# First residual, LN2 sums and dt's rest moved to TensorE and ScalarE; one C product moved from GpSimd to VectorE

## The edit

- The first residual: TensorE opens each output projection bank with `ident` times the rows of the input, and ScalarE copies the bank to `x1`, with its sum over the row by the accumulator (job F); VectorE added before.
- LN2's sums: ScalarE takes the square of the centred row with an accumulated sum (job P) instead of VectorE's statistics. For the last chunk both stay as they were.
- The rest of dt (what the rounded type lost): TensorE subtracts the rounded tile in the bank by a negative identity, ScalarE reads it out (job C1).
- `center` is gone; ScalarE makes its values in job R, and the square too. The Newton step is then four operations on GpSimd.
- Step 14's second C pair goes from GpSimd to VectorE: 11 of 16 are left there.
- All side tables are arranged anew (VectorE's is shown as an example), and the pass before the first chunk has one of its own.

```diff
 DVE_SIDE = [
-    "N0 pre, N1 pre |  |  | ",
-    " |  |  | Y3 post",
+    " |  | N0 pre | N1 pre",
+    " |  | K0 late, Y3 post | ",
     " |  |  | ",
-    "K0 late, F0 post |  |  | ",
-    " | F1 post | F2 post | S0 main",
-    "F3 post | P0 post |  | Y0 main",
-    " |  | P1 post | ",
-    " |  | S1 main | ",
-    "C0 pre |  | K1 late | ",
+    " |  |  | ",
+    " |  | S0 main | ",
+    " |  |  | Y0 main",
+    " |  |  | ",
+    " |  |  | S1 main",
+    " |  | K1 late | ",
     " |  |  | Y1 main",
-    " |  | H0 post, H1 post | S2 main, H2 post",
-    "H3 post, H4 post | H5 post |  | H6 post",
-    "K2 late | H7 post | H8 post | H9 post",
-    " | M0 post | M1 post | Y2 main",
-    " |  | K3 late | S3 main",
+    " |  | H0 post | H1 post, S2 main, H2 post",
+    "H3 post | H4 post | H5 post | H6 post",
+    "H7 post, K2 late | H8 post | H9 post | M0 post",
+    " | M1 post | K3 late | Y2 main",
+    "S3 main |  |  | ",
     " |  |  | ",
 ]
 
 
...
-POOL_STEPS = [s for s in range(STEPS) if s % KG < 3]
+POOL_STEPS = [s for s in range(STEPS) if s % KG < 3 and s != 14]
...
-        NEWTON_STEPS = 5
+        ln2_mean, dt_rest = sem("ln2_mean"), sem("dt_rest")
+        NEWTON_STEPS = 4
...
-        def center(eng, g, i, q):
-
-            var, mv, ve, nw, part, halved = ((ln1_var, mv1, ve1, nw1, ln1_part, ln1_halved) if i == 1
-                                             else (ln2_var, mv2, ve2, nw2, ln2_part, ln2_halved))
-            eng.wait_ge(part, 2 * (q + 1))
-            g.tensor_tensor(ve[:], mv[:, :, 1], consts[:, 0], ALU.add).then_inc(var, 1)
-            g.tensor_tensor(nw[:, 4], mv[:, :, 0], consts[:, 3], ALU.mult)
-            eng.wait_ge(var, q + 1)
-            g.tensor_tensor(nw[:, 3], ve[:], consts[:, 1], ALU.mult).then_inc(halved, 1)
-
         def newton(eng, g, i, q):
 
             rs, nt, nw, root, steps, halved = ((rs1, nt1, nw1, ln1_root, ln1_newton, ln1_halved) if i == 1
-                                                else (rs2, nt2, nw2, ln2_root, ln2_newton, ln2_halved))
-            eng.wait_ge(root, 2 * (q + 1))
-            g.tensor_tensor(nw[:, 0], rs[:], rs[:], ALU.mult).then_inc(steps, 1)
+                                               else (rs2, nt2, nw2, ln2_root, ln2_newton, ln2_halved))
+            eng.wait_ge(halved, q + 1)
+            eng.wait_ge(root, 3 * (q + 1))
+            g.tensor_tensor(nw[:, 1], nw[:, 0], nw[:, 3], ALU.mult).then_inc(steps, 1)
             eng.wait_ge(steps, NEWTON_STEPS * q + 1)
-            eng.wait_ge(halved, q + 1)
-            g.tensor_tensor(nw[:, 1], nw[:, 0], nw[:, 3], ALU.mult).then_inc(steps, 1)
+            g.tensor_tensor(nw[:, 2], nw[:, 1], consts[:, 1], ALU.add).then_inc(steps, 1)
             eng.wait_ge(steps, NEWTON_STEPS * q + 2)
-            g.tensor_tensor(nw[:, 2], nw[:, 1], consts[:, 2], ALU.add).then_inc(steps, 1)
+            g.tensor_tensor(rs[:], rs[:], nw[:, 2], ALU.mult).then_inc(steps, 1)
             eng.wait_ge(steps, NEWTON_STEPS * q + 3)
-            g.tensor_tensor(rs[:], rs[:], nw[:, 2], ALU.mult).then_inc(steps, 1)
-            eng.wait_ge(steps, NEWTON_STEPS * q + 4)
             g.tensor_tensor(nt[:], nw[:, 4], rs[:], ALU.mult).then_inc(steps, 1)
 
...
+                if letter == "C" and i == 1:
+
+                    if isinstance(c, int) and c < 0:
+                        pe.wait_ge(weights_split, 1)
+                    pe.wait_ge(dt_hi, q + 1)
+                    pe.matmul(banks[used("C0", c, AHEAD[when])[0]][:], neg_id[:], dt_st[:], start=False, stop=True,
+                              skip_group_check=True).then_inc(dt_rest, 1)
+                    return
...
+                    if not is_last(q):
+                        if i == 0:
+                            pe.wait_ge(xr_loaded, 16 * (q + 1))
+                        pe.matmul(ps[:, cols], ident[:], xr[:, i, :], start=True, stop=False)
                     pe.wait_ge(gated_ready, M * q + ks[-1] + 1)
                     for k in ks:
-                        pe.matmul(ps[:, cols], gated[odd][:, k, i * P:(i + 1) * P], w_out_sb[:, k, :], start=k == 0 and not (is_last(q) and i % 2), stop=False,
-                                  skip_group_check=is_last(q))
+                        pe.matmul(ps[:, cols], gated[odd][:, k, i * P:(i + 1) * P], w_out_sb[:, k, :],
+                                  start=k == 0 and is_last(q) and i % 2 == 0, stop=False, skip_group_check=is_last(q))
...
+                elif letter == "F":
+
+                    at_least(act, out_stored[i], 16 * (q - 1))
+                    ps, free = wait_filled(act, job[:2], c, when)
+                    nc.scalar.activation(x1[odd][:, i, :], ps[:, 0:D], ACT.Identity, accum_out=sum2[:, i:i + 1]).then_inc(free, 1)
+                elif letter == "P":
+                    if i == 0:
+                        wait_read(act, c, when, "F", range(TT))
+                        nc.scalar.mul(nw2[:, 4], sum2[:], -1.0 / D).then_inc(ln2_mean, 1)
+                    else:
+                        if i == 1:
+                            act.wait_ge(ln2_mean, q + 1)
+                        for t in (2 * i - 2, 2 * i - 1):
+                            last = nc.scalar.activation(xr[:, t, :], x1[odd][:, t, :], ACT.Square, bias=nw2[:, 4, t:t + 1],
+                                                        accum_out=sq2[:, t:t + 1])
+                        last.then_inc(ln2_var, 1)
+                elif letter == "C" and i == 1:
+                    act.wait_ge(dt_rest, q + 1)
+                    b, _ = used("C0", c, AHEAD[when])
+                    nc.scalar.activation(dt_st[64:128], banks[b][64:128], ACT.Identity,
+                                         bias=b_x_sb[64:128, 0:1]).then_inc(freed[b], 1)
...
-                    ve, rs, var, root = (ve1, rs1, ln1_var, ln1_root) if i == 1 else (ve2, rs2, ln2_var, ln2_root)
-                    act.wait_ge(var, q + 1)
-                    nc.scalar.activation(rs[:], ve[:], ACT.Ln).then_inc(root, 1)
-                    act.wait_ge(root, 2 * q + 1)
+                    mv, rs, nw, root, halved = (mv1, rs1, nw1, ln1_root, ln1_halved) if i == 1 else (mv2, rs2, nw2, ln2_root, ln2_halved)
+                    var, over = mv[:, :, 1], 1.0
+                    if i == 1:
+                        act.wait_ge(ln1_part, 2 * (q + 1))
+                    elif is_last(q):
+                        act.wait_ge(ln2_part, 2)
+                    else:
+                        act.wait_ge(ln2_var, 2 * (q + 1))
+                        var, over = sq2[:], 1.0 / D
+                    if i == 1 or is_last(q):
+                        nc.scalar.mul(nw[:, 4], mv[:, :, 0], -1.0)
+                    nc.scalar.activation(nw[:, 3], var, ACT.Identity, scale=-0.5 * over, bias=consts[:, 2, 0:1]).then_inc(halved, 1)
+                    nc.scalar.activation(rs[:], var, ACT.Ln, scale=over, bias=consts[:, 0, 0:1]).then_inc(root, 1)
+                    act.wait_ge(root, 3 * q + 1)
                     nc.scalar.activation(rs[:], rs[:], ACT.Exp, scale=-0.5).then_inc(root, 1)
+                    act.wait_ge(root, 3 * q + 2)
+                    nc.scalar.activation(nw[:, 0], rs[:], ACT.Square).then_inc(root, 1)
...
-                elif letter == "C":
-                    dve.wait_ge(dt_hi, q + 1)
-                    b, _ = used(job[:2], c, AHEAD[when])
-                    v.scalar_tensor_tensor(out=dt_st[64:128], in0=banks[b][64:128], scalar=b_x_sb[64:128, 0:1],
-                                           in1=dt_st[64:128].bitcast(F32), op0=ALU.add,
-                                           op1=ALU.subtract).then_inc(freed[b], 1)
+                    stats(i, x1[odd], st2, mv2, ln2_part, 0)
...
+                        v.tensor_scalar(neg_id[:], ident[:], -1.0, None, ALU.mult)
```

More of the change, by code:

```diff
@@ L51 @@
 PE_SIDE = [
[16 rows of a table removed]
+    "T1 late | S2 late, J3 late",
+    "K0 late | S3 late, T2 late",
+    " | A0 pre, F0 post",
+    "F1 post, F2 post, A1 pre | E0 main, F3 post, B0 pre",
+    " | T3 late",
+    "J4 late, B1 pre | B2 pre, B3 pre, S4 late",
+    "E1 main | ",
+    "J5 late, C0 pre | ",
+    "C1 pre, K1 late, D0 pre | S5 late",
+    "T4 late, E2 main | T5 late, D1 pre, G0 post, G1 post",
+    " | H0 post",
+    "J6 late, J7 late, S6 late | ",
+    "K2 late, S7 late | T6 late, E3 main",
+    "T7 late, I0 post | K3 late",
+    "J0 post, D2 pre | D3 pre, S0 post, J1 post",
+    "J2 post, S1 post | T0 post",
 ]
 ACT_SIDE = [
[16 rows of a table removed]
[16 rows of a table added]
 ]
 DVE_SIDE = [
[2 rows of a table removed]
[2 rows of a table added]
     " |  |  | ",
[12 rows of a table removed]
[12 rows of a table added]
     " |  |  | ",
@@ L111 @@
 POOL_SIDE = [
-    "A1 pre, O1 pre",
     "",
+    "O1 pre",
     "",
@@ L117 @@
     "",
-    "A2 post",
+    "",
     "O2 post",
@@ L139 @@
     "",
+    "K2 late",
     "",
@@ L142 @@
     "",
-    "K2 late",
     "",
@@ L146 @@
     "K3 late",
-    "",
 ]
 PE_LAST = [
[L152 to L167, removed]
+    "T1 late | J3 late",
```

(77 more changed lines are left out.)

## What the kernel has to compute

```python
x = L0_attn_u                                  # (4, 2048, 256), f32
x = x + ssm(layernorm(x))                      # D_INNER 512, D_STATE 16, DT_RANK 16
x = x + ffn(layernorm(x))                      # F 1024, 4 experts, top 2, LoRA of rank 4

def ssm(u):
    x, z = split(u @ W_in.T + b_in)
    dbc = x @ W_x.T + b_x                      # dt's 16 columns, B's 16, C's 16
    delta = softplus(dbc[..., :16] @ W_dt.T + b_dt)
    # for each of 2048 time steps, for each of 512 channels and 16 states
    h = h * exp(delta * A) + x * delta * B
    y = sum_n(h * C) + x * D
    return (y * z * sigmoid(z)) @ W_out.T + b_out

def layernorm(x):                              # no weights
    return (x - mean(x)) / sqrt(var(x) + 1e-5)

def ffn(x):
    w = top 2 of softmax(x @ Wg.T + bg)
    return sum_e(w[e] * (relu(x @ Wi.T + lora_e(x)) @ Wo.T))
```

## Where the time went without the edit

| what | value |
|---|---|
| median of 3 | 1965.87 us (1964.99 to 1971.97) |
| the profiled execution | 1968.13 us, span 1966.3 us |
| TensorE busy | 1628.6 us (83%) |
| VectorE busy | 1823.1 us (93%) |
| ScalarE busy | 1431.6 us (73%) |
| GpSimd busy | 1791.7 us (91%) |
| DMA, mean | 119 GB/s |
| TensorE's granted clock, mean | 0.933 |

### Profiler output for the unedited kernel

How to read it: one execution, slowest core, us unless ns; L and a number is a source line. 1 busy time by engine, 2 the same in 40 slices (tenths; PEclk the granted TensorE clock), 3 DMA queues, 4 the chain that set the end, 5 groups by cost and what they waited for, 6 DMA issues and landing times.

```text
span 1966.3 us, 25727 instructions
## 1 busy us (share of the span) xinstructions
PE 1628.6 (83%) x6816; PEld 808.6 (41%) x6816; DVE 1823.1 (93%) x2246; ACT 1431.6 (73%) x2755; POOL 1791.7 (91%) x780
## 2 busy tenths in 40 slices
PE   3364779898898989889898988889898898988899
PEld 1111224444443444444344444444444444444456
DVE  2799999999999999999999999999999999999951
ACT  3566767877787777878777787877778787777643
POOL 1899999999999999999999999999999999999920
PEclk8666879999899999989999999999999999999999
DMA  4646553544646365464636536463643646265200
GB/s 167 142 112 155 119 138 90 142 123 92 161 111 155 91 152 123 96 151 112 161 84 149 126 92 152 112 165 79 158 118 94 148 111 166 68 156 118 58 14 19
DMA packets 146761, 234.92 MB, mean 119 GB/s; under 512 B 22064, under 2 KB 46896, under 8 KB 146096
## 3 DMA queue, kind: packets, MB, share of 16 engines
q1 hardware_dynamic: 146608, 233.18, 48.7%
HBM read 190.11 MB, written 42.99 MB: 119 GB/s over the span
## 4 chain that ended last, share of the span: by engine, by line
DVE 32%; POOL 23%; issue 17%; PE 17%; ACT 5%; DMA 1%; DVEq 0%; SPq 0%; POOLq 0%; ACTq 0%
POOL hs L1344 14%; DVE decay L1286 13%; DVE hs L1276 8%; DVE hs L1286 7%; POOL hs L1356 6%; PE bank L910 4%; PE bank L932 4%; ACT decay L1089 2%; PE y_ps L946 2%; POOL e_dt L1334 1%; DVE st L1146 1%; POOL z_dt L1323 1%; PE bank L894 1%; PE bank L914 1%; PE bank L884 1%
## 5 line engine op out<-in xcount | busy, mean ns | idle before, releaser
L1344 POOL TENSOR_TENSOR hs<-dx_rep,b_rep 128x2048 f32<-128x2048 f32 x256 | 1161.8, 4541 | 13.4 <-issue 11.1
L1286 DVE TENSOR_TENSOR_SCAN decay<-decay,state,hs 128x512 f32<-128x512 f32 x640 | 796.2, 1277 | 34.2 <-ACT decay L1089 27.4
L1089 ACT ACTIVATE decay<-dt_rep,a_sb 128x512 f32<-128x512 f32 x1024 | 690.0, 685 | 28.7 <-DMA dt_rep<-rep_scratch 10.3
L1286 DVE TENSOR_TENSOR_SCAN hs<-decay,state,hs 128x512 f32<-128x512 f32 x384 | 487.3, 1269 | 4.3 <-ACT decay L1089 3.7
L1356 POOL TENSOR_TENSOR hs<-hs,c_rep 128x1024 f32<-128x1024 f32 x192 | 453.6, 2362 | 6.3 <-ACT state L1103 6.3
L1276 DVE TENSOR_TENSOR hs<-decay,c_rep 128x1024 f32<-128x1024 f32 x320 | 385.1, 1204 | 0.0
L946 PE MATMUL y_ps<-hs,nsum 128*32 128x512 f32 x2048 | 290.3, 641 | 48.8 <-POOL hs L1356 30.6
L910 PE MATMUL bank<-w_i_sb,x_t 128*128 128x512 f32 x484 | 273.5, 693 | 28.9 <-DVE silu L1174 25.5
L868 PE MATMUL bank<-xn_t,w_in_sb 128*128 128x512 f32 x512 | 258.5, 635 | 14.5 <-ACT x_t L996 4.9
L1103 ACT COPY state<-decay 128x2 f32<-128x2 f32 x320 | 51.0, 159 | 266.8 <-DVE hs L1276 260.1
L932 PE MATMUL bank<-w_o_sb,r_t 128*128 128x256 f32 x944 | 224.1, 392 | 2.6 <-ACT r_t L1074 1.8
(11 more groups left out here) (163 smaller groups left out, 1747.7 us busy)
## 6 DMA issues: line engine op xcount, KB each, us to landing
dx_rep<-rep_scratch SPq DMA_DIRECT2D x256, 256.0 KB, 4.7
dt_rep<-rep_scratch SPq DMA_DIRECT2D x256, 256.0 KB, 7.6
b_rep<-bc_scratch SPq DMA_DIRECT2D x256, 64.0 KB, 3.9
rep_scratch<-z_dt SPq DMA_DIRECT2D x64, 256.0 KB, 2.5
rep_scratch<-e_dt SPq DMA_DIRECT2D x64, 256.0 KB, 2.7
c_rep<-bc_scratch SPq DMA_DIRECT2D x256, 64.0 KB, 2.6
xin<-in_u SPq DMA_DIRECT2D x16, 512.0 KB, 4.2
xr<-in_u SPq DMA_DIRECT2D x16, 512.0 KB, 4.3
```

What stands on the lines that cost most here:

```text
L1089: nc.scalar.activation(decay[:, j, :], dt_rep[m % 2][:, j, :], ACT.Exp, scale=a_sb[:, J * s + j:J * s + j + 1]).then_inc(decay_ready, 1)
L1286: v.tensor_tensor_scan(hs[s % 4][:, j, :] if kept else decay[:, j, :], decay[:, j, :], hs[s % 4][:, j, :], state[:, b, n:n + 1], ALU.mult, ...
L1344: nc.gpsimd.tensor_tensor(hs[s % 4][:], dx_rep[m % 2][:], b_rep[:, k, :].unsqueeze(1).to_broadcast([P, J, T]), ALU.mult).then_inc(input_re ...
```

## On the chip

The edit saved 2.4% of the run time.

| kernel | median | against the kernel before, with 95% interval |
|---|---|---|
| before | 1965.43 us | |
| changed | 1917.42 us (1916.74 to 1923.79, 4 runs) | 0.9756 [0.9727, 0.9786] |

The changed kernel is 48 us faster. The two profiled executions took 1968.13 us and 1923.79 us, so the traces show 44 us of it; the one of the changed kernel was the longest of its four, the others took 1916.74 to 1917.42 us.

What follows compares the result with a forecast made beforehand. VectorE and GpSimd were taken to pace the kernel together, VectorE staying the pacer. 3.2 us saved minus 0.7 charged is 2.5 us a chunk, times 16 gives 40: 1965.9 minus 40 is 1926 us, range 1908 to 1950.

Steps and rivals of the forecast that it cites:

- VectorE's saving sets the gain: VectorE, each of 16 passes: 4.7 us leave, a 1.205 us C product comes, net 3.5, taken as 3.2 us.
- What leaves both VectorE and GpSimd shortens each pass: Steady stretch: VectorE busy 118.42 and GpSimd 116.42 of 120 us pace together; work leaving both shortens each of 16 passes.
- The only charge: ScalarE and TensorE, fuller but not full, feed the scans in order; later decay tiles or banks cost 0.7 us a chunk.
- A late bank or decay tile on ScalarE makes it slower: ScalarE's added work delays decay tiles or banks; VectorE waits say 4 us a chunk, ending at 1979 us; slower 0.06.
- the way to the other side: Strongest opposing case: VectorE waits more for ScalarE than the 3.2 us gained, ending at 1979 us; slower 0.06.
- GpSimd has more taken off, so VectorE stays the pacer: Per chunk GpSimd loses some 4.3 us including a 2.37 us C product; VectorE, with less taken off, stays the pacer.
- ScalarE's added busy time: ScalarE, per chunk: four copies, four squares, a half tile and small operations add 6.5 us, 93 to about 99 of 120.

## Review

### Why the prediction's time was right and some of its steps were not

The main cause: VectorE was relieved of 46 us of work, and at the same time the side jobs were set in an order in which that relief does not turn into waits. Neither did it alone. The same operations in the old order, ScalarE's new jobs where VectorE's had stood, took 1989.1 us, 24 us more than the kernel before; the changed kernel with 50.5 us of idle work put on VectorE took 1962.9 us, about the time of before (1965.4); both together took 1917.4 us.

**"VectorE's saving sets the gain": the size was right, in part by luck.** The forecast was 3.2 us a pass off VectorE, minus 0.7 us, 40 us in all. Measured were 45.9 us less busy time on VectorE, 2.9 us a chunk, and passes shorter by 2.7 us (114.1 to 111.4 on average). The time fell by 48 us, and 1917 lies in the range of 1908 to 1950. The luck is in the order of the side jobs, on which the forecast did not rest: the same saving in the old order gave 1989.1 us, outside the range. Nor were the changed passes alike, as the forecast had them: eight took 109.8 to 112.5 us, at a mean granted clock of TensorE of 0.97 or more, and five 113.4 to 114.1 us, at 0.91 to 0.94.

**"What leaves both VectorE and GpSimd shortens each pass": this step failed.** It was read from averages, 98.7% and 97% busy, as if the two loads could be traded freely along a pass. In the kernel before they could not. With VectorE's LN2 statistics left out (15.5 us less busy) it took 1965.0 us; with one of GpSimd's C products cut (32.6 us less) 1966.7 us; with both 1961.6 us. The work taken off came back as waits where the in-order queues meet: with the statistics left out VectorE waited 6.4 us for GpSimd's products, against 0.2 us before, and 6.2 us for TensorE's sums over states, against 1.8 us, in 1480 us. One such meeting was tried. Once a pass GpSimd waited for the root of the first LayerNorm, 1.6 us, and four steps later VectorE had caught up with its products. With GpSimd freed of that wait, and its and VectorE's loads kept, the kernel before took 1953.1 us, 12 us less. But with both engines lightened on top of that it took 1951.2 us, only 2 us less again. So that wait is a part of the reason and not the whole; what else holds the old order stays open.

The Trainium skill, on the page Perfetto Trace Analysis, section Identifying the Most-Contended Engine, has the engine of highest occupancy optimized first. In the kernel before that was VectorE, and 15.5 us off it were worth about 1 us; in the new order the rule held, where 50.5 us more on it cost 45.5 us. Occupancy named the engine, the waits decided whether its load counted.

**The new order of the side jobs had no term: the largest omission.** The only charge, 0.7 us a chunk, was for fuller queues on ScalarE and TensorE. With all the new operations, old against new order is 1989.1 against 1917.4 us. One part of it was shown by itself: the changed kernel with only the first LayerNorm's jobs set a step earlier took 1941.7 us, 24 us more than the changed kernel. Its GpSimd waited 41.3 us for ScalarE's last value of the root in 1480 us, and VectorE then 23.5 us for GpSimd, in 51 scans; with the jobs a step later the first wait is gone and the second is 1.8 us.

**"A late bank or decay tile on ScalarE makes it slower": right in kind, for the old order.** With ScalarE's and TensorE's new jobs set where VectorE's had stood, GpSimd waited 51.2 us for the root's square in 1480 us, VectorE 26.5 us for TensorE's bank of the feed-forward and 24.2 us for ScalarE's decay tiles, and the kernel was 24 us slower than before; the prediction had named 1979 us, 13 us more than before, as the way to the other side. The wait for that bank was read from the traces only: it was 0.35 us a pass before, 0.7 us where GpSimd was freed and both engines lightened, 2.2 us there.

**"GpSimd has more taken off, so VectorE stays the pacer": nearly.** With step 14's pair back on GpSimd the changed kernel took 1927.9 us, 10.5 us slower, although VectorE had 12.5 us less to do. GpSimd then ended the first LayerNorm's Newton step late, ScalarE waited 23.0 us for it, against 2.8 us, and VectorE 23.9 us for decay tiles, against 10.4 us. The two engines stay close enough that one product of 2.4 us a pass decides. GpSimd itself lost 56.9 us, 3.6 a chunk, against the 4.3 us forecast.

**ScalarE's added busy time was overestimated**, 6.5 us a pass against 4.4 us (70.8 us in 16), though its durations were not. The copy takes 0.365 us and the square 0.497 us, and each brings 0.19 us for reading the accumulator: 5.0 us a chunk for four of each, against 4.7 us forecast. The durations of all its instructions add up to 1562.3 us before and 1670.9 us after, 6.8 us a chunk more. What was left out is that they overlap one another in the trace, so that busy time grows by less; for VectorE the prediction had taken 0.92 for that, for ScalarE nothing. ScalarE was busy 1238.54 of 1480 us after.

### What to carry to other kernels

When two in-order engines are both nearly always busy (here 98.7% and 97%), look for where each waits for the other within a pass before pricing a saving: work removed ahead of such a place can come back as a wait there. Leaving a suspected cost out entirely tells in one run whether the time follows it. Moving work and moving the places of the waits are one change: here the same operations were 24 us slower or 48 us faster than the kernel before by order alone.

### What was unexpected

- The place of a handful of small operations costs more than the operations: GpSimd's four Newton operations on 128x4 take 0.2 us each, and with the first LayerNorm's jobs set a step earlier the kernel took 24 us more.
- Short VectorE operations cost less than their duration: eleven statistics of 0.404 us in each of 15 passes added 50.5 us of busy time, 0.31 us each. The Trainium skill, on the page Vector Engine (DVE) Microarchitecture Reference, section Measured stream behaviour on trn2, has 1.0417 ns a column and about 75 ns an instruction after overlap; for 256 columns that is an estimate of 0.34 us, near to what this trace shows.
- 4 columns in place of 512 in one of GpSimd's C products, 32.6 us less busy in all, changed the time by less than can be measured, in a kernel where GpSimd was busy 1448.88 of 1480 us.
